# Two stages of a four-layer stack rearranged: image spectra, and attention with a softmax over the features

**Profile.** The page is one execution under the profiler, slowest core; times in us unless marked ns, Lnnn a source line. Parts: engine busy times, 40 slices in busy tenths (PEclk is TensorE's granted clock), DMA queues, the critical chain, the costliest instruction groups (busy, mean ns, idle before and its releaser), DMA issues. The chain is left out here.

```text
span 4280.6 us, 82985 instructions
## 1 busy us (share of the span) xinstructions
PE 3565.7 (83%) x29212; PEld 2324.1 (54%) x29212; DVE 3206.4 (75%) x6232; ACT 2645.7 (62%) x5167; POOL 2463.2 (58%) x2894
## 2 busy tenths in 40 slices
PE   7998599999999999999999979668884985668767
PEld 4766255555555555555555547436663643356546
DVE  3999488888888888888888954647985855169754
ACT  5886477777787778777777621015765627148552
POOL 3898378778877877878788410006875412012750
PEclk7999599999999999999999965676776877789688
DMA  3000100000000000000000051250000001700233
GB/s 84 24 26 29 34 4 18 14 21 21 14 19 21 21 11 21 21 21 11 21 21 15 17 122 46 77 192 26 26 6 5 1 21 22 273 9 1 70 90 113
DMA packets 271010, 172.57 MB, mean 40 GB/s; under 512 B 41648, under 2 KB 249977, under 8 KB 268537
## 3 DMA queue, kind: packets, MB, share of 16 engines
q1 hardware_dynamic: 270600, 167.25, 13.5%
HBM read 116.59 MB, written 50.60 MB: 39 GB/s over the span
## 5 line engine op out<-in xcount | busy, mean ns | idle before, releaser
L1177 DVE TENSOR_TENSOR_SCAN mam_hs<-mam_dA,mam_ps_b 128x1024 f32<-128x1024 f32 x512 | 1156.3, 2275 | 2.4 <-PE mam_ps_b L965 2.1
L979 PEld LDWEIGHTS mam_ps_h<-mam_ident,mam_hs 128*128 128x128 f32 x4096 | 460.4, 146 | 427.2 <-issue 422.9
L965 PE MATMUL mam_ps_b<-mam_DB,mam_dtxt 32*128 32x512 f32 x2048 | 590.2, 652 | 84.9 <-DVE mam_hs L1177 81.5
L1105 ACT ACTIVATE mam_dA<-mam_dt,mam_A 128x496 f32<-128x496 f32 x1024 | 649.3, 703 | 0.7
L1113 ACT COPY mam_hTb<-mam_ps_h 128x512 f32<-128x512 f32 x768 | 424.1, 582 | 323.3 <-PE mam_ps_h L979 319.3
L979 PE MATMUL mam_ps_h<-mam_ident,mam_hs 128*128 128x128 f32 x4096 | 585.7, 288 | 28.1 <-ACT mam_hTb L1113 26.7
L1187 DVE COPY mam_hTb<-mam_ps_h 128x512 f32<-128x512 f32 x256 | 175.8, 687 | 178.7 <-PE mam_ps_h L979 178.7
L763 POOL TENSOR_SCALAR mam_tap<-mam_xcp,mam_cw 128x512 f32<-128x512 f32 x180 | 282.0, 1567 | 17.6
L991 PE MATMUL mam_ps_y<-mam_hTb,mam_WC 128*32 128x128 f32 x8192 | 281.4, 278 | 0.4 <-issue 0.4
L991 PEld LDWEIGHTS mam_ps_y<-mam_hTb,mam_WC 128*32 128x32 f32 x8192 | 212.6, 111 | 122.2 <-issue 92.8
L965 PEld LDWEIGHTS mam_ps_b<-mam_DB,mam_dtxt 32*128 32x128 f32 x2048 | 158.2, 186 | 220.3 <-issue 218.9
(11 more groups left out here) (715 smaller groups left out, 8656.1 us busy)
## 6 DMA issues: line engine op xcount, KB each, us to landing
moe_wg<-in_L_ffn_weight SPq DMA_DIRECT2D x32, 1024.0 KB, 8.2
rnn_xr<-x SPq DMA_DIRECT2D x23, 512.0 KB, 5.6
l1y_wh<-mode_weights SPq DMA_DIRECT2D x16, 544.0 KB, 3.7
gat_hg<-in_x SPq DMA_DIRECT2D x16, 512.0 KB, 7.3
h<-gat_out SPq DMA_DIRECT2D x32, 256.0 KB, 2.3
mam_ht<-h SPq DMA_DIRECT2D x128, 64.0 KB, 2.0
mam_hr<-h SPq DMA_DIRECT2D x128, 64.0 KB, 2.0
mam_xt<-in_x SPq DMA_DIRECT2D x128, 64.0 KB, 2.0
```

The lines of the kernel that those rows point to most:

```text
L965: last = pe.matmul(ps_b[w % 2][:, n, :], steps[r, g * P:(g + 1) * P], DB[r, g, :, :].rearrange("p s t -> p (s t)"), start=True, stop=True, ...
L979: last = pe.transpose(ps_h[n][:, q * P:(q + 1) * P], hs[:, w % 3, c:c + P], ident[:, :])
L1105: act.activation(dA[:, h, :, n, 1:], dt[:, i % 2, h, :].rearrange("p (q t) -> p q t", q=Q)[:, :, 1:], ACT.Exp, scale=A[:, h, n:n + 1]).the ...
L1177: dve.tensor_tensor_scan(hs[:, w % 3, :], dA[:, h, first:first + 2, :, :].rearrange("p q s t -> p (q s t)"), ps_b[w % 2][:, :, :].rearrang ...
```

**Starting point.**

| What | Value |
| --- | --- |
| Time, median of 3 runs | 4277.44 us (4263.03 to 4278.32) |
| The profiled execution's own time, and its span | 4282.28 us, 4280.6 us |
| Busy share: TensorE, VectorE, ScalarE, GpSimd | 83%, 75%, 62%, 58% |
| Mode products, first start to start of the Gram products | 2616.7 to 2639.78 us |
| Gram products on TensorE | 27.23 us from 2639.78 us |
| First pass: first and last shift of the queries | 3804.2 and 3970.8 us |
| First pass, one step: TensorE waits for ScalarE | 0.28 us before it turns the rows, 0.19 us before the keys |
| Second pass: first scaling, last store issued | 3984.5 and 4071.8 us |
| Second pass, one tile on GpSimd: power, two short ones, residual | 1.04, 0.20, 0.23, 1.18 us |

**Task.**

```python
# layer 1: truncated spectra of each normalised image (32 row modes, 17 column modes)
xft = jnp.fft.rfftn(x, axes=(-2, -1), norm='forward')
top = jnp.einsum('bihw,iohw->bohw', xft[:, :, :mh, :mw], wc[:, :, :mh])
bot = jnp.einsum('bihw,iohw->bohw', xft[:, :, -mh:, :mw], wc[:, :, mh:])
...
# layer 3: attention with a softmax of the queries over the 32 features of a head, of the keys over all rows
qkv = jnp.einsum('hwc,oc->hwo', x, w_in).reshape(N, 3, HEADS, DIM_HEAD)
q = jax.nn.softmax(q, axis=-1) / np.sqrt(DIM_HEAD)
k = jax.nn.softmax(k, axis=0)
context = jnp.einsum('nhd,nhe->hde', k, v / N)
out = jnp.einsum('hde,nhd->nhe', context, q)
out = jnp.einsum('hwd,cd->hwc', out.reshape(H, W, HEADS * DIM_HEAD), w_out) + b_out
out = (out - out.mean(-1)) / jnp.sqrt(out.var(-1) + EPS) * ln_w
```

**Change tried.** Three things change. In `token_spectra` a row of modes and its mirror (k and -k) come from one product with twice the columns: the even table is read twice through a broadcast, the two odd tables side by side, and the result goes to two places that mirror each other in the bank. There are 33 products in three groups where there were 63 in four. In the first pass of `softmax_attention` the multiplication by the reciprocal of the softmax's denominator moves from VectorE to GpSimd, with two buffers for the denominators. In the second pass the moments and deviations are taken for two tiles at once, and six banks hold the products where four did.

```diff
-            for n, ky in enumerate(ROWS):
...
-                last = pe.matmul(dst, o1[:, abs(ky), :], tcols[:, 0, :], start=True, stop=(ky == 0))
-                if ky:
-                    last = pe.matmul(dst, o1[:, h + abs(ky), :], tcols[:, 1 if ky > 0 else 2, :], start=False, stop=True)
+            twice = tcols[:, 0, :].unsqueeze(1).broadcast_to([P, 2, 2 * NKX])
+            for m, group in enumerate(PAIRS):
...
+                    if ky in (0, HK):
+                        dst, even, odd = dst[:, a, :], tcols[:, 0, :], tcols[:, 2, :]
+                    else:
+                        dst, even, odd = dst[:, a:b + 1:b - a, :], twice, tcols[:, 1:3, :]
+                    last = pe.matmul(dst, o1[:, ky, :], even, start=True, stop=(ky == 0))
+                    if ky:
+                        last = pe.matmul(dst, o1[:, h + ky, :], odd, start=False, stop=True)
...
@@ softmax_attention, GpSimd
+            def query_divide(n):
+                pool.wait_ge(den_ready, n + 1)
+                pool.tensor_tensor(q[:, n % 3, :, :], q[:, n % 3, :, :],
+                                   den[:, n % 2, :].unsqueeze(2).broadcast_to([P, R * H, D]), ALU.mult
+                                   ).then_inc(q_ready, 1)
+
-            for n in range(N):
-                deviations(n)
+            for n in STEPS:
+                if tiles(n - 2):
+                    query_divide(n - 2)
+                if tiles(n + 2):
+                    deviations(n + 2)
...
-            def out_deviations(m):
-                pool.wait_ge(vz_ready, m + 1)
-                if m >= 2:
-                    pool.wait_ge(z_scaled, m - 1)
-                step(pool.tensor_tensor(rstd[:, m % 2, :], ve[:, m % 2, :], half[:, :], ALU.pow))
...
+            def out_deviations(p):
+                pool.wait_ge(vz_ready, p + 1)
+                if p >= 2:
+                    pool.wait_ge(z_scaled, 2 * (p - 1))
+                step(pool.tensor_tensor(rsz[:, p % 2, :], vez[:, p % 2, :], halfz[:, 0, :], ALU.pow))
...
-            for m in range(N + 2):
-                if tiles(m):
-                    out_deviations(m)
-                if tiles(m - 2):
-                    residual(m - 2)
+            for p in range(N // 2 + 1):
+                if p < N // 2:
+                    out_deviations(p)
+                if p >= 1:
+                    residual(2 * p - 2)
+                    residual(2 * p - 1)
@@ softmax_attention, VectorE
-            def query_divide(n):
+            def denominators(n):
                 dve.wait_ge(q_exp, n + 1)
-                step(dve.tensor_reduce(den[:, :], q[:, n % 3, :, :], AX.X, ALU.add))
-                step(dve.reciprocal(den[:, :], den[:, :]))
-                TT(q[:, n % 3, :, :], q[:, n % 3, :, :], den[:, :].unsqueeze(2).broadcast_to([P, R * H, D]), ALU.mult
-                   ).then_inc(q_ready, 1)
+                if n >= 2:
+                    dve.wait_ge(q_ready, n - 1)
+                step(dve.tensor_reduce(den[:, n % 2, :], q[:, n % 3, :, :], AX.X, ALU.add))
+                dve.reciprocal(den[:, n % 2, :], den[:, n % 2, :]).then_inc(den_ready, 1)
...
-            for m in range(N + 2):
-                if tiles(m):
-                    out_moments(m)
-                if tiles(m - 2):
-                    gain(m - 2)
+            for p in range(N // 2 + 1):
+                if p < N // 2:
+                    out_moments(p)
+                if p >= 1:
+                    gain(2 * p - 2)
+                    gain(2 * p - 1)
```

More of the change, by code:

```diff
@@ L1326, in token_spectra @@
     NP = 2 * h
-    NB = 4
-    PER = 8
+    HK = NKY // 2
+    NS = HK - 2
+    PAIRS = [range(1, HK // 2), range(HK // 2, HK - 1), (HK - 1, HK, 0)]
+    NB = len(PAIRS)
     UNITS = BT // R
@@ L1398, in batch, with mode_slots, slots @@
             return slice(b * T, (b + 1) * T)
+        def mode_slots(m):
+            return ps_x[m % 2][:, 0:NS * 2 * NKX].rearrange("p (s k) -> p s k", s=NS)
+        def slots(ky):
+            if ky in (0, HK - 1, HK):
+                return {0: (3, 3), HK - 1: (0, 2), HK: (1, 1)}[ky]
+            low = 1 if ky < HK // 2 else HK // 2
+            return ky - low, NS - 1 - (ky - low)
         @block.sync
@@ L1568, in _ @@
             pe.wait_ge(red_ready, B)
-            for n, ky in enumerate(ROWS):
-                if n % PER == 0 and n >= 2 * PER:
-                    pe.wait_ge(x_read, n // PER - 1)
-                dst = ps_x[n // PER % 2][:, (n % PER) * 2 * NKX:(n % PER + 1) * 2 * NKX]
-                last = pe.matmul(dst, o1[:, abs(ky), :], tcols[:, 0, :], start=True, stop=(ky == 0))
-                if ky:
-                    last = pe.matmul(dst, o1[:, h + abs(ky), :], tcols[:, 1 if ky > 0 else 2, :], start=False, stop=True)
-                if n % PER == PER - 1:
-                    last.then_inc(x_done, 1)
+            twice = tcols[:, 0, :].unsqueeze(1).broadcast_to([P, 2, 2 * NKX])
+            for m, group in enumerate(PAIRS):
+                if m >= 2:
+                    pe.wait_ge(x_read, m - 1)
+                for ky in group:
+                    a, b = slots(ky)
+                    dst = mode_slots(m)
+                    if ky in (0, HK):
[5 more added lines that the diff above has]
+                        last = pe.matmul(dst, o1[:, h + ky, :], odd, start=False, stop=True)
+                last.then_inc(x_done, 1)
             pe.wait_ge(z_read, NZU)
@@ L1625, in _ @@
             act.copy(zp[:, :], ps[len(parts) % 4][0:NP, 0:BT]).then_inc(z_read, 1)
-            for m in range(NB):
+            for m, group in enumerate(PAIRS):
                 act.wait_ge(x_done, m + 1)
-                act.copy(xh[:, m * PER:(m + 1) * PER, :, :],
-                         ps_x[m % 2][:, 0:PER * 2 * NKX].rearrange("p (k a x) -> p k a x", k=PER, a=2)
-                         ).then_inc(x_read, 1)
+                if m < 2:
+                    moves = ((group[0], 0, NS // 2), (NKY - group[-1], NS // 2, NS // 2))
+                else:
+                    moves = ((HK - 1, 0, 3), (0, 3, 1))
+                for row, slot, n in moves:
+                    last = act.copy(xh[:, row:row + n, :, :].rearrange("p k a x -> p k (a x)"),
+                                    mode_slots(m)[:, slot:slot + n, :])
+                last.then_inc(x_read, 1)
             act.wait_ge(g_done, 1)
@@ L3623, in softmax_attention @@
         ve, rstd, nb = (s.sb(n, [P, 2, R]) for n in ("ve", "rstd", "nb"))
-        mx, den = s.sb("mx", [P, R * H]), s.sb("den", [P, R * H])
+        stz, mvz = s.sb("stz", [P, 2 * R, 6]), s.sb("mvz", [P, 2, 2 * R, 2])
+        vez, rsz, nbz, halfz = (s.sb(n, [P, 2, 2 * R]) for n in ("vez", "rsz", "nbz", "halfz"))
+        mx, den = s.sb("mx", [P, R * H]), s.sb("den", [P, 2, R * H])
         tm, nm, fac = s.sb("tm", [P, 1]), s.sb("nm", [P, 4]), s.sb("fac", [P, 4])
@@ L3631, in softmax_attention @@
             s.ps(n) for n in ("ps_t", "ps_k", "ps_e", "ps_m", "ps_q", "ps_r", "ps_x"))
-        ps_z = [ps_t, ps_k, ps_e, ps_q]
+        ps_z = [ps_t, ps_k, ps_e, ps_q, ps_m, ps_r]
+        NZ = len(ps_z)
         (loaded, made, w_done, w_ready, ve_ready, nb_ready, u_ready, turned, uT_ready, k_done, k_read, nm_ready,
@@ L3635, in softmax_attention @@
          a_done, a_read, c_done, c_ready, ct_done, ct_ready, g_done, g_ready, z_done, vz_ready, nz_ready, z_scaled,
-         z_gained, out_ready, dch, pch) = (
+         z_gained, out_ready, den_ready, dch, pch) = (
             s.sem(n) for n in (
@@ L3641, in softmax_attention @@
                 "c_ready", "ct_done", "ct_ready", "g_done", "g_ready", "z_done", "vz_ready", "nz_ready",
-                "z_scaled", "z_gained", "out_ready", "dch", "pch"))
+                "z_scaled", "z_gained", "out_ready", "den_ready", "dch", "pch"))
         stored = [s.sem(f"stored{j}") for j in range(4)]
@@ L3666, in _ @@
             step(pool.memset(half[:, :], -0.5))
+            step(pool.memset(halfz[:, :, :], -0.5))
             fill_identity(pool, step, ident)
@@ L3682, in deviations @@
                 pool.tensor_scalar(nb[:, n % 2, :], nb[:, n % 2, :], -1.0, None, ALU.mult).then_inc(nb_ready, 1)
-            for n in range(N):
-                deviations(n)
+            def query_divide(n):
[8 more added lines that the diff above has]
+                    deviations(n + 2)
             pool.wait_ge(loaded, 64)
             pool.tensor_scalar(bo_b[:, :], bo_b[:, :], 1.0 / H, None, ALU.mult).then_inc(made, 1)
-            def out_deviations(m):
-                pool.wait_ge(vz_ready, m + 1)
-                if m >= 2:
-                    pool.wait_ge(z_scaled, m - 1)
-                step(pool.tensor_tensor(rstd[:, m % 2, :], ve[:, m % 2, :], half[:, :], ALU.pow))
-                step(pool.tensor_tensor(nb[:, m % 2, :], mv[:, m % 2, :, 0], rstd[:, m % 2, :], ALU.mult))
-                pool.tensor_scalar(nb[:, m % 2, :], nb[:, m % 2, :], -1.0, None, ALU.mult).then_inc(nz_ready, 1)
+            def out_deviations(p):
```

(30 more changed lines are left out.)

**Estimate beforehand.** The prediction took TensorE to bound the spectra, the chain between key maxima the first pass and GpSimd the second. Savings of 11, 4 and 9 us sum to 24: 4277.4 - 24 = 4253 us, range 4238 to 4267.

**Effect.** New time over old: 0.9889, so faster.

The changed kernel takes 4229.85 us, the median of four runs (4208.1 to 4237.2), against 4273.3 us (4263.03 to 4278.32) for the kernel before in the same comparison. The ratio is 0.9889 with a 95% interval of 0.9867 to 0.991: 1.1% faster, about 47 us by the ratio and 43 us by the medians.

What follows compares the result with a forecast made beforehand.

Steps and rivals of the forecast that it cites:

- the sum of 24 us: Whole kernel: savings of 11 us in the spectra, 4 us in the first pass and 9 us in the second.
- The spectra, 11 us forecast: Spectra: TensorE sets the pace; 33 products at 0.37 us take 12 us instead of 23.1, saving 11 us.
- The first pass, 4 us forecast: Attention's first pass: multiplication leaves VectorE, but the chain limits the step to about 5.3 us from 5.42, saving 4 us.
- the 0.46 forecast: First pass: multiplication on GpSimd costs 0.36 us more plus a hand-over of about 0.1 in each step's chain.
- 0.28 and 0.19 us of waits for ScalarE: First pass: the chain's only slack per step, where TensorE waits, becoming free as VectorE's work shrinks.
- The second pass, 9 us forecast: Attention's second pass: GpSimd bound; a pair falls from 5.46 to about 4.65 us, 13 us less about 4 for fill.
- what was allowed for: Second pass: about 4 us for filling and draining the longer pipeline.
- The way to a slower end: First pass stretched 0.46 us in 32 steps, 15 us; second pass gains nothing, pays 4: 4285 us; chance of slower 0.03.

Runs made afterwards that it cites:

- the attention alone: The changed kernel with the spectra of the kernel before put back; 4256.75 us, ratio 0.9959 against the kernel before.
- the spectra alone: The changed kernel with the attention of the kernel before put back, only the paired products staying; 4241.64 us, ratio 0.992 against the kernel before.

**Why the prediction missed.**

The main cause of the measured gain is in the spectra: the paired mode products, half as many, keep TensorE at its full clock, for themselves and for the Gram products behind them, and that stretch is 29.2 of about 46 us shorter. The faster attention gives the other 17.0 us. The forecast was 4253 us with a range of 4238 to 4267; 4229.85 us lies below it. The direction was right, and the sum of 24 us was half of what came.

The clock is the larger share of the gain in the spectra. Mode and Gram products together took 51.0 us before and 22.1 us after. With every wide product made twice, so 66 of 68 columns, they kept the full clock and took 29.4 us. With 33 products cut to 34 columns they lost it and took 37.0 us. So the full clock alone, with about as many products, was worth about 22 us and the halved number alone about 14 us; both together give 29 us, as the two overlap in the mode products.

**The spectra, 11 us forecast, 29 us measured: the step that failed.** The prediction took 0.37 us per product, the mean over the 63 products before, and multiplied it by 33. That the wide product costs no more than the narrow one held: at full clock the narrow ones start every 0.22 us (measured with 33 narrow products) and the wide ones take 7.4 us for 33, 0.22 us each. But the mean mixed two clocks. The first 4 us ran at 1.00 and the other 19 us at 0.51, and the row that the sum stood on shows both, a minimum of 277 ns and a median of 406 ns. The prediction carried the slow clock over to the wide products, and these did not lose the clock. Two runs show that the width made the difference: twice as many wide products, 14.8 us of them, stayed at 1.00, and the same 33 products cut to 34 columns fell to half clock after 5.2 us. And the prediction did not look at what comes behind: the Gram products, unchanged, went from 27.9 to 14.7 us, because they ran at the clock that the mode products left, 0.50 before and 1.00 after. These 13.2 us were in no term of the sum.

**The first pass, 4 us forecast, 13 us measured: a mis-sized term.** The mechanism was right: with the multiplication on GpSimd the limit is no longer VectorE's work but the chain from key maximum over denominators, GpSimd's multiplication, turned queries, turned rows and keys to the next maximum, and VectorE now waits 0.22 us a step in it. The multiplication cost 1.05 us as taken from another block, and the chain from the key maximum to the turned queries grew by 0.42 us (2.54 to 2.96), close to the 0.46 forecast. What was too small is the slack in the chain behind it. The prediction counted 0.28 and 0.19 us of waits for ScalarE; with these its own terms give 5.42 + 0.46 - 0.47 = 5.41 us a step, so the 5.3 us that it used does not follow from them. The rows of the kernel before from the turned queries to the keys:

```profile
3884.98 0.42 PEld L3759 LDWEIGHTS sma_ps_r<-sma_ident,sma_q 128*128 128x128 f32 x4 [0.74 <-DVE sma_q L3908]
...
3885.68 0.42 PEld L3724 LDWEIGHTS sma_ps_t<-sma_ident,sma_u 128*128 128x128 f32 x4 [0.28 <-ACT sma_u L3805]
...
3886.51 0.30 PEld L3731 LDWEIGHTS sma_ps_k<-sma_uT,sma_wT 128*128 128x128 f32 x2 [0.40 <-issue]
```

From the turned queries' start to the next maximum the chain took 2.88 us before (3884.98 to 3887.86) and 2.00 us after (3859.06 to 3861.06), so there were 0.88 us of slack. Turned queries to turned rows shrank by about 0.3 us, these to the keys by 0.4 and the keys to the maximum by 0.2. In the last piece the maximum had been waiting for VectorE's own queue, which no bracket in the timeline shows, because a busy engine has no idle time. The step came out at 4.96 us and not at 5.3.

**The second pass, 9 us forecast, 4 us measured: a mis-sized term the other way.** GpSimd is the limit, as said, and the longer fill costs about what was allowed for: from the last shift to the first scaling 17.2 us after 13.7. But from the first scaling to the last store only 7.4 us were saved and not 13, as the pair takes 4.96 us, not 4.65, since the power took 2.12 us and not the 1.69 us of its shape elsewhere. With the gain's weights in PSUM, so that VectorE's multiplication reads only one operand from SBUF, the power took 1.67 us in all 16 pairs. The price was right for GpSimd undisturbed. The pair then took 4.66 us, nearly the figure forecast, though partly by luck: some of it was now a wait for a short addition on VectorE in front of the power.

The two engines' work overlapped before the change too. What pairing changed is which begins first: before, the power began at 4019.69 us and the multiplication 0.47 us later, and they took 1.04 and 0.69 us, as their shapes do in the first pass; after, the multiplication began 0.66 us ahead of the power (3960.68 and 3961.34 us), while GpSimd's residual addition was still running, and they took 1.25 and 2.12 us. That the order decides is read from these traces; no run changed the order alone. The Trainium skill, in "SBUF — State Buffer", section "SBUF: two separate sides", says that VectorE and GpSimd have one port pair in common as an exclusive lock: an operation of VectorE with two SBUF inputs and one of GpSimd that reads SBUF cannot hold it together, and whichever starts first has it for its whole length. The trace agrees where the power began under the multiplication, 2.12 against 1.67 us. It does not where the power began first: the multiplication that began during it still took 0.69 us.

The way to a slower end, with the first pass stretched by its full 0.46 us a step, did not come: the step became 0.46 us shorter.

**What to carry to other kernels.**

A mean duration on TensorE is only a price if the granted clock was the same throughout: where a row's minimum and median stand apart, as 277 and 406 ns did here, cut the stretch at the clock before multiplying, and look at the stages behind, which here inherited the clock. Widening a run of narrow products can be worth more downstream than in the stage itself: with about as many products, the wide ones took 8 us off the mode products and 13 us off the Gram products. Before an operation goes to GpSimd or is regrouped there, see which work of VectorE with two SBUF operands it will then run beside, and which of the two begins first.

**What the runs showed of the hardware.**

TensorE lost half its clock while it was never idle: in the 23.10 us of mode products before, products and weight loads were each busy for 23.10 us in the profile, and the granted clock fell from 1.00 to 0.51 after 4 us. Products of 34 columns behind loads of 128 rows did this in three traces (the kernel before, the attention alone, the halved products); products of 68 columns did it in none of four others, where the clock was 1.00 for the 7.4 or 14.8 us that they took (the changed kernel, the spectra alone, the doubled products, the gain with one operand from SBUF). The Trainium skill, in "TensorE: Matmul & The Clock Gate", section "Part 1: The HAM clock gate (the "warmup" mystery)", says that the slow clock is the default and activity releases it; the trace adds that an engine shown as fully busy can still be handed the slow one.

Once lost, the clock did not come back through 27 us of Gram products of 128 columns behind loads of 65 rows, which ran at 0.50 throughout; the same products ran at 1.00 throughout when they began there. Products between 34 and 68 columns wide were not tried, nor the Gram products ahead of the narrow ones.
